# Expert layer of a multi-gate mixture of experts: seven block products of sums instead of eight

## The chip, the cores and the metric

One core of one Trainium2 chip runs the whole kernel. The metric is the device time of one execution in microseconds (us), less is better. All numbers are float32 at the inputs and at the output.

## The reference

Per token row b (2048 of them) with D = H = 1024, E = 8 experts, T = 4 tasks and towers of 512 units:

```python
expert_out = relu(einsum('bd,ehd->bhe', x, We))            # 8 products of 2048x1024 by 1024x1024
gate  = softmax(einsum('bd,ted->bet', x, Wg), axis=1)      # over the 8 experts, for each task
gated = einsum('bhe,bet->bht', expert_out, gate)           # weighted sum over the experts
h1    = relu(einsum('bht,tkh->bkt', gated, Wt1))           # 4 products of 2048x1024 by 1024x512
out   = einsum('bkt,tk->bt', h1, Wt2)
```

## The kernel before

The 2048 rows are worked in 4 chunks of 512 (4 tiles of 128 rows). In each chunk come 16 expert steps (8 experts x 2 column halves of 512) and then 4 tower steps. A step's right operand is a slab of 1024 x 512 weights, in two halves of 1 MB (`raw0`, `raw1`).

Every product keeps float32 accuracy by a split: high = the operand rounded to the fast type, low = operand - high, and high x high + high x low + low x high in one accumulator (`product`, L346). So a unit (one tile of 128 rows by 512 columns, inner length 1024) is 8 x 3 = 24 matmuls with 512 moving columns each, and a chunk has 64 expert units and 16 tower units.

Who does what for a step:
- SyncE (SP) loads the two halves of the next slab (`load`, L143) once `low_made` shows that the half is used up.
- ScalarE (ACT) makes `slab_high` (L258) in four pieces of 1024 elements a partition, when TensorE has done the step before last, and applies ReLU in place in the accumulators (L276).
- GpSimd (POOL) makes `slab_low = raw - slab_high` (L222), also in four pieces.
- VectorE (DVE) adds each unit into four task accumulators, `gated[i, t] += gate * z[i]` (L474, for expert 0 L472 without the sum). `gated` holds both column halves of a tile.

After the last expert the accumulators are turned for the towers: VectorE transposes 32x32 blocks (L484), SP writes a tile and task to `blocks` in DRAM (L152) and reads it back over other partitions (L160, four DMAs a block, of pieces of 1 KB) into a ring of four `gt_raw`; ScalarE and VectorE split it (`gt_high` L283, `gt_low` L490), TensorE does the tower unit, and `head` (L497) applies ReLU, multiplies by `wt2` and sums. While the towers run, the next chunk's x and first slab are loaded and split through the same `raw`. In the first chunk x lies in `gated`, and its low parts come from VectorE.

The gates are a product of `wg_split` with x (L381, L382: 16 matmuls of 512 columns a chunk, `gate_parts`), a fold by a small matmul (L390) and a softmax on VectorE.

Each engine's order is the order of the code, with semaphores between engines. Loops over chunks and experts are loops of the program.

## Time and profile before

| | |
|---|---|
| median of 3 runs | 1802.1 us (1798.61 to 1805.42) |
| profiled execution | span 1798.7 us, first to last instruction |
| TensorE matmul busy | 1771.4 us, 98% |
| VectorE busy | 936.7 us, 52% |
| GpSimd busy | 810.5 us, 45% |
| ScalarE busy | 542.1 us, 30% |
| DMA | 244.66 MB, mean 136 GB/s |

The profile gives no separate total for its own execution; its span lies 3.4 us under the median of the runs. Busy shares are means over stages: the expert steps and the tower steps load VectorE, GpSimd and the DMA engines differently. Matmul records overlap (one lasts 390 ns while the next starts 227 ns after it), so the pitch from start to start, not the duration, is the cost of a matmul.

### The profile page before, as it was taken

How to read it: one execution, taken by the hardware profiler on the slowest of the kernel's cores; microseconds unless marked ns; L12 is line 12 of the kernel's file. 1: busy time of each engine (PE TensorE's matmuls, PEld its weight loads, DVE VectorE, ACT ScalarE, POOL GpSimd, SP SyncE). 2: the span in 40 equal slices, each digit the busy share in tenths (PEclk: the TensorE clock that was granted, in tenths of full speed). 3: DMA queues.
4: the chain of work that ended last, by engine and by line, in shares of the span. 5: the costliest groups of instructions: out<-in, count | busy, mean ns of one | idle time of the engine just before them, and what ended most of it. 6: DMA issues, size and time to landing. Idle time of an engine off the chain costs nothing.

```text
span 1798.7 us, 21771 instructions
## 1 busy us (share of the span) xinstructions
PE 1771.4 (98%) x7776; PEld 1457.7 (81%) x7776; DVE 936.7 (52%) x1331; ACT 542.1 (30%) x662; POOL 810.5 (45%) x339
## 2 busy tenths in 40 slices
PE   7999999999999999999999999999999999999999
PEld 6888888877888888887788888888778888888877
DVE  4555445575345544567444455446744455445663
ACT  4222222234222222223422222222332222223232
POOL 5444444446544444444644444444474444444442
PEclk9999999999999999999999999999999999999999
DMA  5222332298332332239832222224973222222493
GB/s 213 94 93 98 104 101 96 97 305 274 107 102 96 104 103 94 93 116 298 257 107 105 95 93 93 93 93 144 303 229 116 94 93 93 93 93 93 149 299 113
DMA packets 71148, 244.66 MB, mean 136 GB/s; under 512 B 8032, under 2 KB 40928, under 8 KB 49888
## 3 DMA queue, kind: packets, MB, share of 16 engines
q1 hardware_dynamic: 71136, 244.51, 41.7%
q8 instruction: 6, 0.10, 0.0%
q14 instruction: 6, 0.05, 0.0%
HBM read 210.89 MB, written 33.59 MB: 136 GB/s over the span
## 4 chain that ended last, share of the span: by engine, by line
PE 43%; issue 34%; POOL 15%; DMA 5%; SPq 2%; DVE 1%; ACT 0%; POOLq 0%; ACTq 0%; DVEq 0%
PE z L349 14%; POOL slab_low L222 14%; PE z L351 14%; PE z L350 14%; DMA blocks<-gated 3%; SPq L160 1%; DMA raw<-x 1%; DMA raw<-wt 1%; POOL x_low L222 0%; DVE gt_low L490 0%; DVE gated L474 0%; ACT gt_high L283 0%; POOLq L243 0%; DMA gt_raw<-blocks 0%; PE parts_ps L382 0%
## 5 line engine op out<-in xcount | busy, mean ns | idle before, releaser
L222 POOL TENSOR_TENSOR slab_low<-raw,slab_high 128x1024 fp32r<-128x1024 f32 x320 | 775.1, 2457 | 929.6 <-ACT slab_high L258 929.5
L474 DVE SCALAR_TENSOR_TENSOR gated<-z,gate,gated 128x512 f32<-128x512 f32 x896 | 610.9, 745 | 582.7 <-ACT z L276 582.7
L349 PE MATMUL z<-slab_high,x_high 128*128 128x512 f32 x2048 | 798.2, 390 | 11.6 <-DVE wg_split L514 11.6
L350 PE MATMUL z<-slab_low,x_high 128*128 128x512 f32 x2048 | 797.6, 389 | 0.0
L351 PE MATMUL z<-slab_high,x_low 128*128 128x512 f32 x2048 | 797.4, 389 | 0.0
L349 PEld LDWEIGHTS z<-slab_high,x_high 128*128 128x128 f32 x2048 | 384.9, 188 | 91.8 <-issue 11.6
L350 PEld LDWEIGHTS z<-slab_low,x_high 128*128 128x128 f32 x2048 | 385.0, 188 | 80.0
L351 PEld LDWEIGHTS z<-slab_high,x_low 128*128 128x128 f32 x2048 | 384.9, 188 | 79.9
L276 ACT ACTIVATE z<-z 128x512 f32<-128x512 f32 x256 | 149.0, 582 | 958.8 <-PE z L351 958.8
L258 ACT ACTIVATE slab_high<-raw 128x1024 fp32r<-128x1024 f32 x320 | 313.3, 1049 | 48.9 <-PE z L349 23.5
L349 PE MATMUL z<-slab_high,gt_high 128*128 128x512 f32 x512 | 202.3, 395 | 12.3 <-DVE gt_low L490 12.1
L350 PE MATMUL z<-slab_low,gt_high 128*128 128x512 f32 x512 | 200.2, 391 | 0.0
L351 PE MATMUL z<-slab_high,gt_low 128*128 128x512 f32 x512 | 200.1, 391 | 0.0
L490 DVE TENSOR_TENSOR gt_low<-gt_raw,gt_high 128x1024 fp32r<-128x1024 f32 x64 | 99.8, 1560 | 63.6 <-ACT gt_high L283 63.4
L349 PEld LDWEIGHTS z<-slab_high,gt_high 128*128 128x128 f32 x512 | 96.5, 188 | 41.8 <-issue 22.2
L283 ACT ACTIVATE gt_high<-gt_raw 128x1024 fp32r<-128x1024 f32 x64 | 67.5, 1058 | 163.0 <-PE z L351 96.4
L351 PEld LDWEIGHTS z<-slab_high,gt_low 128*128 128x128 f32 x512 | 96.5, 189 | 20.3
L350 PEld LDWEIGHTS z<-slab_low,gt_high 128*128 128x128 f32 x512 | 96.4, 188 | 19.5
L472 DVE TENSOR_SCALAR gated<-z,gate 128x512 f32<-128x512 f32 x128 | 85.8, 743 | 50.4 <-ACT z L276 50.4
L497 DVE SCALAR_TENSOR_TENSOR z<-z,wt_all 128x512 f32<-128x512 f32 x64 | 44.1, 690 | 97.0 <-PE z L351 96.9
L484 DVE STREAM_TRANSPOSE gated<-gated 128x1024 f32<-128x1024 f32 (+1 forms) x80 | 81.2, 1023 | 1.1
L222 POOL TENSOR_TENSOR x_low<-raw,x_high 128x1024 fp32r<-128x1024 f32 x12 | 34.4, 2884 | 23.6 <-ACT x_high L258 23.6
(30 smaller groups left out, 92.5 us busy)
## 6 DMA issues: line engine op xcount, KB each, us to landing
raw<-we SPq DMA_DIRECT2D x127, 1024.0 KB, 5.1
raw<-wt SPq DMA_DIRECT2D x32, 1024.0 KB, 7.3
blocks<-gated SPq DMA_DIRECT2D x64, 512.0 KB, 4.5
gt_raw<-blocks SPq DMA_DIRECT2D x256, 128.0 KB, 4.7
raw<-x SPq DMA_DIRECT2D x6, 1024.0 KB, 10.0
gated<-x SPq DMA_DIRECT2D x4, 512.0 KB, 8.1
raw<-we SPq DMA_DIRECT2D x2, 512.0 KB, 6.5
wt_all<-wt SPq DMA_DIRECT2D x1, 1024.0 KB, 12.5
```

The lines of the kernel that those rows point to most:

```text
L222: return eng.tensor_tensor(low[:, q * KP:(q + 1) * KP, :], value, high[:, q * KP:(q + 1) * KP, :].bitcast(F32), ALU.subtract)
L258: return nc.scalar.activation(high[:, q * KP:(q + 1) * KP, :], value, ACT.Copy)
L276: nc.scalar.activation(z[i][:, :], z[i][:, :], ACT.Relu).then_inc(relu_made, 1)
L283: nc.scalar.activation(gt_high[u % 2][:, :, :].rearrange("p k (q i) -> p q k i", i=B), gt_raw[u % RING][:, :, :, :], ACT.Copy).then_inc(gt ...
L349: first = nc.tensor.matmul(z[i][:, :], left_high, right_high, start=(k == 0), stop=False)
L350: nc.tensor.matmul(z[i][:, :], left_high, right_low, start=False, stop=False)
L351: last = nc.tensor.matmul(z[i][:, :], left_low, right_high, start=False, stop=(k == KT - 1))
L472: last = nc.vector.tensor_scalar(acc, z[i][:, :], g, None, ALU.mult)
L474: last = nc.vector.scalar_tensor_tensor(out=acc, in0=z[i][:, :], scalar=g, in1=acc, op0=ALU.mult, op1=ALU.add)
L484: return nc.vector.transpose(part, part)
L490: nc.vector.tensor_tensor(gt_low[u % 2][:, :, :].rearrange(rows, i=B), gt_raw[u % RING][:, :, :, :], gt_high[u % 2][:, :, :].bitcast(F32). ...
L497: nc.vector.scalar_tensor_tensor(out=z[i][:, :], in0=z[i][:, :], scalar=0.0, in1=wt2_all[:, t, :], op0=ALU.max, op1=ALU.mult, accum_out=re ...
```

## The change

Two experts are now worked as a pair. With x of a chunk cut in four blocks (2 row halves x 2 halves of the inner length) and the weights of the two experts, for one column half, cut in four blocks (2 experts x 2 halves of the inner length), the 2x2 block product needs eight block products in the plain way. The Winograd form of Strassen's method makes it of seven, whose operands are sums of blocks:

- left operands: A11, A12, A22 and four sums S1 to S4 of x blocks, made once a chunk (`x_sum`, VectorE) and kept split in `left_high`, `left_low`;
- right operands, seven for each pair of experts and column half: W11, W21, W22, and T1 to T4, sums of weight blocks. In chunk 0 VectorE makes each T in place in `raw` (`spare_sum`, 128x2048 from two SBUF operands) and SP writes it to `spare` in DRAM; later chunks load it from there;
- the seven results are combined: two are copied from the accumulator by ScalarE (`copy_p1`, `copy_p5`, `copy_v`: three copies for each row tile), and VectorE adds them (`add_c11`, `add_c22`, `add_c12`); other sums come from accumulating a product on top of another in the same bank. Then ReLU and the weighting by the gates as before.

A chunk now has 8 steps of 7 products. A product is 2 row tiles x 12 matmuls of 512 columns. The rights go through rings of four (`raw`, `right_high`, `right_low`, 1 MB each). `pieces` sets GpSimd's instructions: two of 1024 elements in chunk 0 and for tower rights, one of 2048 otherwise.

The column halves are now the outer order: steps 0 to 3 do the first half of all experts, steps 4 to 7 the second. `gated` holds one half only. After step 3 it is turned and written to `blocks[0]`, after step 7 to `blocks[1]`. A tower unit is halved too: 32 jobs of 12 matmuls a chunk, two of them (kh = 0, 1) into one bank; what is read back is a block of 128x512 in pieces of 512 bytes, through a ring of four. `gate_parts` becomes 40 matmuls with 256 columns a chunk. All loops are written out, so the program is longer.

```diff
+            def load_after(c, n):
+                if c == 0 and RING <= n < EXPERT_RIGHTS + RING:
+                    s, j = (n - RING) // PRODUCTS, (n - RING) % PRODUCTS
+                    if j == W11:
+                        sp.wait_ge(spare_made, spares(s, T1))
+                    if j == T1:
+                        sp.wait_ge(spare_made, spares(s, T2))
+                    if j == T2:
+                        sp.wait_ge(spare_made, spares(s, T4))
+                    if j in SPARE:
+                        sp.wait_ge(spare_out[n % RING], spare_outs(s, j))
+                if n >= RING:
+                    sp.wait_ge(low_made, low(c, n - RING))
...
+                load(c, n)
...
+            def to_partitions(c, g):
+                t, kh, i = tower(g)
+                if kh:
+                    sp.wait_ge(second_out[t][i], (c + 1) * 16)
+                if g >= RING:
+                    sp.wait_ge(gt_low_made, gt(c, g - RING))
+                for q in range(P // B):
+                    sp.dma_start(gt_raw[i][q * B:(q + 1) * B, :, :, :].rearrange("h q k i -> h q (k i)"),
+                                 blocks[kh, i][:, t * N:(t + 1) * N].rearrange("(q h) (r c) -> r h q c", h=B, r=P // B)[q]
+                                 ).then_inc(gt_in[i], 16)
...
+            def expert_step(c, s):
+                half, last = s // PAIRS, s == STEPS - 1
+                add_c11(c, s, 0)
+                add_c11(c, s, 1)
+                if c == 0 and s == 0:
+                    softmax(0, bank_b[1][0])
+                for h in range(2):
+                    weigh(c, s, C11, h, bank_a[h])
+                if c == 0:
+                    spare_sum(s, T4)
+                    if not last:
+                        spare_sum(s + 1, T1)
+                add_c22(c, s, 0)
+                add_c22(c, s, 1)
+                for h in range(2):
+                    weigh(c, s, C22, h, bank_a[h])
+                if c == 0 and not last:
+                    spare_sum(s + 1, T2)
+                add_c12(c, s, 0)
+                add_c12(c, s, 1)
...
+                weigh(c, s, C12, 0, bank_e[0])
...
+                weigh(c, s, C12, 1, bank_e[1])
...
+                if c == 0 and not last:
+                    spare_sum(s + 1, T3)
+                for h in range(2):
+                    weigh(c, s, C21, h, bank_b[s % 2][h])
...
+            def spare_sum(s, j):
+                n = s * PRODUCTS + j
+                b = n % RING
+                dve.wait_ge(raw_in[b], loads(0, n))
+                if j == T1:
+                    dve.wait_ge(raw_in[(n - 2) % RING], loads(0, n - 2))
+                    nc.vector.tensor_tensor(raw[b][:, :, :], raw[b][:, :, :], raw[(n - 2) % RING][:, :, :],
+                                            ALU.subtract).then_inc(spare_made, 1)
```

VectorE in the expert steps. Before, in the loop over experts (`relu_made` is ScalarE's ReLU of a unit, `unit_read` the unit that this accumulator took before):

```order
L467 ISA [waits relu_made]
L474 ISA [waits unit_read]
L474 SCALAR_TENSOR_TENSOR gated<-z,gate,gated 128x512
L474 ISA
L474 SCALAR_TENSOR_TENSOR gated<-z,gate,gated 128x512
L474 ISA
L474 SCALAR_TENSOR_TENSOR gated<-z,gate,gated 128x512
```

Now, in chunk 0, from the weighting of C11 of step 1 on (L713 is the sum T4 of this step, L702 T1 and L706 T2 of the next, `raw_in` the landing of their operands):

```order
L719 TENSOR_TENSOR bank_a<-bank_a,term 128x512 [waits job_done,p1_copied] x2
L750 SCALAR_TENSOR_TENSOR gated<-bank_a,gate,gated 128x512 [waits bank_read,relu_made]
L750 SCALAR_TENSOR_TENSOR gated<-bank_a,gate,gated 128x512 x3
L750 SCALAR_TENSOR_TENSOR gated<-bank_a,gate,gated 128x512 [waits bank_read,relu_made]
L750 SCALAR_TENSOR_TENSOR gated<-bank_a,gate,gated 128x512 x3
L713 TENSOR_TENSOR raw<-raw 128x2048 [waits raw_in1]
L702 TENSOR_TENSOR raw<-raw 128x2048 [waits raw_in2,raw_in0]
L725 TENSOR_TENSOR bank_a<-bank_b,term 128x512 [waits bank_read,job_done,p5_copied] x2
```

VectorE's queue has two sums with landed operands as a condition between the weighting of C11 and the adds of C22.

SP in chunk 0. Before, in the loop over expert steps:

```order
L140 ISA [waits low_made]
L140 DMA raw<-we 128x2048
L147 REGISTER_ALU
L140 ISA [waits low_made]
L140 DMA raw<-we 128x2048
```

Now, one step's worth of chunk 0 (from the load of the next step's W11, which waits for the sum T4, to the next T2; `spare_out` is the landing of a written sum):

```order
L222 DMA raw<-we 128x2048 [waits low_made,spare_out2,spare_made]
L222 DMA raw<-we 128x2048 [waits low_made,spare_out3]
L244 DMA spare<-raw 128x2048 [waits spare_made]
L222 DMA raw<-we 128x2048 [waits low_made]
L222 DMA raw<-we 128x2048 [waits low_made,spare_out1]
```

The load of T1's block (the second but last row) is now behind two loads and a write of a sum on one queue.

SP in the towers, before and now (a read back of one block, and what stands before and after it):

```order
L152 DMA blocks<-gated 128x1024 [waits turned]
L160 DMA gt_raw<-blocks 32x4x256 [waits blocks_out3]
L160 DMA gt_raw<-blocks 32x4x256 x3
```

```order
L258 DMA blocks<-gated 128x512 [waits turned]
L267 DMA term<-blocks 32x4x128 [waits gt_low_made,second_out10]
L267 DMA term<-blocks 32x4x128 x3
```

There are twice as many of these, each of half the size (`term` is the memory of the ring `gt_raw`).

## Rows read from the trace of the kernel before

**Rows 1.** The page: span, busy time of each engine.
```profile
span 1798.7 us, 21771 instructions
PE 1771.4 (98%) x7776; PEld 1457.7 (81%) x7776; DVE 936.7 (52%) x1331; ACT 542.1 (30%) x662; POOL 810.5 (45%) x339
```

**Rows 2.** Waits of PE, whole span: us in total, times, longest.
```profile
PE z L349 <- DVE gt_low L490: 12.1, 14, 2.5
PE z L349 <- DVE wg_split L514: 11.6, 1, 11.6
```

**Rows 3.** Timeline of PE, expert step: start us, us, engine, line.
```profile
150.06 0.39 PE L349 MATMUL z<-slab_high,x_high 128*128 128x512 f32 x1
...
170.46 0.39 PE L349 MATMUL z<-slab_high,x_high 128*128 128x512 f32 x1
```

**Rows 4.** Timeline of PE, gate fold of chunk 0.
```profile
28.56 1.07 PE L390 MATMUL logits_ps<-fold,gated 64*128 64x32 f32 x8
29.56 0.50 PE L349 MATMUL z<-slab_high,x_high 128*128 128x512 f32 x1
```

**Rows 5.** Groups by line and form: busy, mean ns, idle before.
```profile
L258 ACT ACTIVATE slab_high<-raw 128x1024 fp32r<-128x1024 f32 x320 | 313.3, 1049 | 48.9 <-PE z L349 23.5 <-DMA raw<-we 17.2 <-DMA raw<-wt 8.2
...
L276 ACT ACTIVATE z<-z 128x512 f32<-128x512 f32 x256 | 149.0, 582 | 958.8 <-PE z L351 958.8
...
L484 DVE STREAM_TRANSPOSE gated<-gated 128x512 f32<-128x512 f32 x32 | 22.8, 712 | 1.1
```

**Rows 6.** Timeline of DVE and POOL, expert step (four instructions each).
```profile
150.28 2.73 DVE L474 SCALAR_TENSOR_TENSOR gated<-z,gate,gated 128x512 f32<-128x512 f32 x4 [2.71 <-ACT z L276]
151.21 9.50 POOL L222 TENSOR_TENSOR slab_low<-raw,slab_high 128x1024 fp32r<-128x1024 f32 x4 [12.24 <-ACT slab_high L258]
```

**Rows 7.** Timeline of DVE and POOL, towers of chunk 0.
```profile
365.84 1.18 DVE L490 TENSOR_TENSOR gt_low<-gt_raw,gt_high 128x1024 fp32r<-128x1024 f32 x1
...
393.45 10.55 POOL L222 TENSOR_TENSOR slab_low<-raw,slab_high 128x1024 fp32r<-128x1024 f32 x4 [10.63 <-ACT slab_high L258]
...
399.05 2.69 DVE L490 TENSOR_TENSOR gt_low<-gt_raw,gt_high 128x1024 fp32r<-128x1024 f32 x1 [2.63 <-ACT gt_high L283]
```

**Rows 8.** Timeline of SP and ACT, start: x in quarters of 512 KB.
```profile
0.75 0.40 SPq L201 DMA_DIRECT2D gated<-x  x1
...
5.18 1.06 ACT L258 ACTIVATE x_high<-gated 128x1024 fp32r<-128x1024 f32 x1 [3.15 <-DMA gated<-x]
...
10.48 1.06 ACT L258 ACTIVATE x_high<-gated 128x1024 fp32r<-128x1024 f32 x1 [0.49 <-DMA gated<-x]
...
13.00 1.06 ACT L258 ACTIVATE x_high<-gated 128x1024 fp32r<-128x1024 f32 x1 [0.23 <-DMA gated<-x]
```

**Rows 9.** DMA issues, whole span: count, KB each, us to landing.
```profile
raw<-we SPq DMA_DIRECT2D x127, 1024.0 KB, 5.1
blocks<-gated SPq DMA_DIRECT2D x64, 512.0 KB, 4.5
gt_raw<-blocks SPq DMA_DIRECT2D x256, 128.0 KB, 4.7
```

**Rows 10.** DMA issues, 372 to 440 us (towers of chunk 0).
```profile
gt_raw<-blocks SPq DMA_DIRECT2D x54, 128.0 KB, 6.6
```

**Rows 11.** Line L160: issue ns min/median/max.
```profile
L160 SPq DMA_DIRECT2D gt_raw<-blocks x256: 302/433/1532, 358.0 to 1768.9; - x128
```

**Rows 12.** Windows: us, busy of PE, PEld, DVE, ACT, POOL, PE clock, DMA share, GB/s.
```profile
372.00:440.00 68.00, 66.52 (x290) 53.77 (x290) 39.91 (x49) 27.00 (x27) 39.77 (x15) 1.00 1.00 308
...
600.00:700.00 100.00, 100.00 (x443) 82.81 (x442) 51.30 (x76) 25.80 (x34) 42.62 (x18) 1.00 0.31 105
...
1334.00:1338.00 4.00, 4.00 (x13) 3.10 (x12) 2.74 (x3) 2.00 (x2) 3.47 (x2) 0.59 0.37 86
```

**Rows 13.** Timeline of PE, end of chunk 2.
```profile
1325.66 0.49 PE L349 MATMUL z<-slab_high,gt_high 128*128 128x512 f32 x1 [1.70 <-DVE gt_low L490]
...
1333.55 0.52 PE L349 MATMUL z<-slab_high,gt_high 128*128 128x512 f32 x1 [2.18 <-DVE gt_low L490]
```

More of the change, by code:

```diff
@@ new lines, in high, with pieces, low, loads @@
+        def high(c, n):
+            return c * RIGHTS + n + 1
+        def pieces(c, n):
+            return 2 if c == 0 or n >= EXPERT_RIGHTS else 1
+        def low(c, n):
+            return sum(pieces(d, m) for d in range(c) for m in range(RIGHTS)) + sum(pieces(c, m) for m in range(n + 1))
+        LOADS = EXPERT_RIGHTS // RING + TOWER_RIGHTS // RING * (P // B)
+        def loads(c, n):
+            more = c + (n >= RIGHTS - 2 and c + 1 < CHUNKS) if n % RING >= 2 else 0
+            of_towers = max(0, (n - EXPERT_RIGHTS) // RING + 1) * (P // B - 1)
+            return (c * LOADS + n // RING + 1 + of_towers + more) * 16
@@ L208, in _, with load_x0 @@
+            def load_x0(kh, half):
+                rows = slice(half * HALF_ROWS, (half + 1) * HALF_ROWS)
+                sp.dma_start(gated[:, kh, :, rows], x[0, :, kh * KQ:(kh + 1) * KQ, rows]
+                             ).then_inc(x0_in[kh * 2 + half], 16)
+            load_x0(0, 0)
+            load(0, W11)
+            load_x0(1, 0)
+            load(0, W21)
+            load_x0(0, 1)
+            load_x0(1, 1)
+            load(0, T1)
+            load(0, T2)
             sp.dma_start(wg_raw, wg).then_inc(wg_in, 16)
-            for q in range(1, PIECES):
-                load_x0(q)
@@ L333, in _ @@
+            right_highs(0, W21)
+            left_highs(0, S1)
+            left_highs(0, S2)
+            left_highs(0, S3)
+            left_highs(0, S4)
+            left_highs(0, A22)
             act.wait_ge(wg_in, 16)
             nc.scalar.activation(wg_split[:, :, 0:GATES], wg_raw, ACT.Copy).then_inc(wg_high_made, 1)
-            for q in range(1, PIECES):
-                x0_highs(q)
-            slab_highs(0, 0, 0, halves=(1,))
-            with act.Fori(0, CHUNKS - 1) as c:
-                experts(c)
-                towers(c, last=False)
@@ new lines, in tower_unit @@
+            def tower_unit(c, g):
+                t, kh, i = tower(g)
+                n = EXPERT_RIGHTS + g // TILES
+                if i == 0:
+                    right_split(c, n)
+                pe.wait_ge(gt_low_made, gt(c, g))
+                if kh == 0:
+                    if t == 0:
+                        pe.wait_ge(bank_read, seen(c, STEPS - 1, C22, i) if i < 2 else seen(c, STEPS - 2, C21, i - 2))
+                    elif t == 1:
+                        pe.wait_ge(bank_read, seen(c, STEPS - 1, C12 if i < 2 else C21, i % 2))
+                    else:
+                        pe.wait_ge(bank_read, headed(c, t - 2, i))
+                product(tower_banks[t % 2][i], gt_high[i], gt_low[i], n % RING, kh == 0
+                        ).then_inc(job_done, 1)
@@ new lines, in add_c12, with weigh @@
+            def add_c12(c, s, h):
+                dve.wait_ge(v_copied, step(c, s, h))
+                dve.wait_ge(job_done, job(c, s, 5, h))
+                nc.vector.tensor_tensor(bank_e[h][:, :], bank_e[h][:, :], term[2 + h][:, :], ALU.add
+                                        ).then_inc(c12_added, 1)
+            def weigh(c, s, k, h, bank):
+                half, pair = s // PAIRS, s % PAIRS
+                i = h if k in (C11, C12) else 2 + h
+                e = 2 * pair + (k in (C12, C22))
+                opens = pair == 0 and k in (C11, C22)
+                dve.wait_ge(relu_made, relu(c, s, k, h))
+                if not opens:
+                    before = {C11: (s - 1, C12), C12: (s, C11), C22: (s - 1, C21), C21: (s, C22)}[k]
+                    dve.wait_ge(bank_read, seen(c, *before, h))
+                elif half:
+                    dve.wait_ge(first_out[i], (c + 1) * 16)
@@ L475, in add_expert @@
                                                               op0=ALU.mult, op1=ALU.add)
[L476 to L488 removed]
+                last.then_inc(bank_read, 1)
@@ L552 @@
+            spare_sum(0, T3)
+            gate_parts_copied(0, bank_b[1])
+            dve.wait_ge(wt2_in, 16)
+            for c in range(CHUNKS):
+                for s in range(STEPS):
+                    expert_step(c, s)
+                towers(c)
 def kernel(r_x, L0_rec_We, L0_rec_Wg, L0_rec_Wt1, L0_rec_Wt2):
```

863 lines of the change are left out of this document (542 added, 321 removed).

## The prediction

> **What bounds the kernel now.** I read the busy times first, then TensorE's own waits, then one expert step of the timeline, and last the towers. TensorE is busy for 98% of the span [rows 1], and in the whole span it waits only 11.6 us at the start and 12.1 us for `gt_low` [rows 2]. Inside an expert step matmuls start at an even pitch: from 150.06 to 170.46 us there are 90 of them, so 0.2267 us each [rows 3]. The kernel is bound by the number of matmuls. The other engines have air on average, but the change spends that air, so their durations matter more than their shares: a chunk's expert part will be set by whichever engine closes its loop last.
>
> **Matmuls removed.** Per chunk 64 units x 24 = 1536 expert matmuls become 8 x 7 x 24 = 1344; over 4 chunks 768 fewer, 768 x 0.2267 = -174.1 us. Towers keep 384 a chunk.
>
> **Gate product.** 16 matmuls of 512 columns (3.6 us a chunk) become 40 of 256. No row has 256 columns. Half of 0.2267 is 0.113 and is the floor; the eight fold matmuls of 32 columns start within 1.00 us, 0.125 each, a pace that their weight loads set [rows 4]; the ceiling is 0.2267. I take 0.125: 5.0 us, +1.4 a chunk, +5.5 in all (ends +3.6 and +21.8).
>
> **Start.** TensorE waits for the low part of `wg_split`, which now stands on VectorE behind four x sums and seven x lows. A 512 KB transfer lands at 5.18 us and later ones every (13.00 - 10.48) / 2 = 1.26 us [rows 8], so 2.52 us per MB. The last x block has 4 MB in all on the queue up to it: 5.2 + 7 x 1.26 = 14.0 us. Nine operations of 128x1024 with two SBUF operands follow, 1.18 us each [rows 7], some beside GpSimd, which adds waits (below) of some 3 us, then the low part: TensorE starts near 28.5 us, not 11.6: +17 (ends +14, +22).
>
> **Chunk 0.** Here the weight sums are made, and this is the part that decides. A step is 7 x 24 x 0.2267 = 38.1 us of TensorE. VectorE does 32 weightings and 6 adds, 2.73 / 4 = 0.68 us each [rows 6] (the adds have no row; one accumulator and one SBUF operand, as the weighting), 26.0 us, and four sums of 128x2048. Twice 1.18 is 2.36, less one start-up: 2.25 us. These have two SBUF operands, as `gt_low` has. `gt_low` takes 1.18 us alone, but 2.69 beside GpSimd, whose four instructions last 10.55 us there and 9.50 elsewhere [rows 6, 7]. The numbers fit one reading: `gt_low` waits until the running GpSimd instruction (2.4 us each) ends, then GpSimd waits for it. 393.45 + 3 x 2.375 = 400.6, plus 1.1 is 401.7, where it ended. So a sum costs 2.25 plus 0 to 2.4 of waiting; I take 1.0.
> The Trainium skill (GPSIMD Engine Reference, Key points) says that GpSimd shares its SBUF interfaces with VectorE and that instructions with two SBUF inputs contend. [...]
>
> VectorE's order now holds a wait that no engine can work around. Count from the end of the second C11 add: weighting C11 5.5; T4 until 8.7. Only then may SP load the next W11; behind it on the same queue come W21, the write of T4 and the load that the next T1 needs. A 1 MB transfer lands 5.1 us after its issue [rows 9] and three more take 3 x 2.52: T1's operand lands at 8.7 + 12.7 = 21.4, and VectorE stands idle for 12.7 us. Behind it are queued the adds of C22, which TensorE's seventh product waits for. GpSimd is idle by then, so T1 ends at 23.7; two adds 25.0; weighting C22 30.5; T2 33.7; adds 35.1; weighting C12 40.6; T3 43.8; weighting C21 49.3; adds of the next step 50.6. A step takes 50.6 us, against 38.1. GpSimd (14 x 2.375 + 4 x 2.25 = 42.3) and the DMA engines (11 MB x 2.52 = 28 us) are below that. ScalarE has 7 x 2.1 + 14 x 0.58 = 22.8 [rows 5].
> From TensorE's start at 28.5: two products 10.9, gate product 5.0, half a product 2.7, fold 1.0, half-speed start of the clock and softmax some 5: 53. Seven loops, 354, give 407; the 16 transposes between the column halves, 0.71 each [rows 5], stand in the loop: 11.4, 419; then T4 8.7, its high 2.1, its low 4.75 and the last product 5.4: 440. That is 411 us for 311 us of matmuls: +101. Ends: VectorE at its bare work (35.0, under 38.1), then only fill and drain remain, +10; every sum waiting 2.4 and a queue half as fast again, 60 us a step, +165. I take the middle since each of its terms is a row.
>
> **Chunks 1 to 3, experts.** The sums come ready from DRAM. GpSimd needs 7 x 4.75 = 33.3 of 38.1 us, VectorE 26.0, and a right operand is ready some 8 us ahead of its product (its slot's product ends, high 2.1, low 4.75, three products of 5.4 lie between). They hide. The 16 transposes after step 3 put VectorE 11.4 us later than its usual 8.4 us behind TensorE. The C11 adds of step 4 end 21.2 us into it instead of 11.7, then ReLU 0.6, high 2.1, low 4.75: 28.7, for a product due at 27.2. With the writes of `blocks[0]`, which stand on SP behind loads, I take 3 us a chunk, +9 (ends 0, +20).
>
> **Towers.** Jobs are half as long, the ring is still four. Before, a slot had 4 x 5.44 = 21.8 us; now 4 x 2.72 = 10.9. The loop: three of four issues of 0.43 [rows 11] 1.3, landing 4.7 over the run and 6.6 in busy towers [rows 9, 10], `gt_high` 0.58, `gt_low` 0.6 and 0 to 2.4 waiting, handovers 0.4: 8.6 to 10.5. It fits, barely, when nothing else is queued; a 1 MB load ahead costs 2.5. At the entry VectorE also has the last weightings and transposes to do. I take 8 us lost a chunk against 3.0 before: +20 (ends 0, +70). This takes in that a pair of 2 us waits dropped the clock to 1.2 GHz for some 3.5 us (granted 0.59 over 4 us), 1.6 us lost [rows 12, 13].
> The pieces read back shrink from 1 KB to 512 bytes. No row shows such a piece; bounds are half the time of a 1 KB piece and the same time, which would double the read time while the DMA engines already show a share of 1.00 at 308 GB/s [rows 12].
> The Trainium skill (DMA: Bandwidth & Descriptors, Why small descriptors are slow) gives about 3 extra cycles a packet beside one per 32 bytes. An estimate from it: 38 cycles for two pieces instead of 35 for one, 9% more, and the ring would stay closed. No run here shows this size.
>
> **The sum.** 1798.7 - 174.1 + 5.5 + 17 + 101 + 9 + 20 = 1777. The span lies 3.4 us under the median of the runs, so 1780.5 against 1802.1.
>
> **Rivals.**
> A, chunk 0 keeps TensorE's pace. For: VectorE's bare work, 35.0 us, and GpSimd's 42.3 are near 38.1; SP might have T1's load out earlier than I think. Against: the queue order, which is fixed. If only GpSimd's 42.3 binds, +34 instead of +101: 1714; if nothing does, +10: 1690.
> B, the tower ring binds; this is the slower side. For: DMA share 1.00 in the towers [rows 12], twice the pieces, twice the SP issues of 0.43 us (128 a chunk, 55 of 87 us). Against: landings of 4.7 over the run, and the first four blocks are written long before. With pieces as dear as those of 1 KB I put the landing at 8.6: loop 12.5, eight rounds of 1.6 more and the entry, 20 a chunk instead of 8: 1828. Slower than before by 0.5% it gets from a loop of 11.9, a landing of 8.0.
> C, VectorE and GpSimd share their port finely, so a sum takes 2.25 x 2.69 / 1.18 = 5.1 us whenever GpSimd runs. For: 2.69 alone would read so. Against: the end times above. Three of four sums a step meet GpSimd, +1.9 each: 56.3 a step, +40: 1820.
>
> **How the numbers follow.** Forecast 0.50, with its own range 1755 to 1805 (3 us a step on seven loops, 5 us a chunk in the towers); A 0.17, B 0.18, C 0.08, the rest 0.07 for mixed losses on the slow side. That the matmuls are not saved is no case, since the count is in the code. About 0.5%, 9 us, is what a measurement of this kernel tells from no change: below 1793 is faster. Of the forecast 0.37 lies there, with A 0.17 and a little: 0.55. Same takes 0.12 of the forecast and the edges of B and C: 0.18. Slower the rest: 0.27. The range 1695 to 1835 leaves out half of A's lower case and the worst of B.
>
> **What would show it.** In chunk 0 VectorE idles some 12 us a step before L702, released by a DMA into `raw`, and the step's period is near 50 us; in chunks 1 to 3 it is 38.1. TensorE's first matmul near 28.5 us. Tower jobs: 32 in 87 us plus some 8. If L702 hardly waits, or a chunk 0 step is near 38 or 42, A holds; if TensorE waits for `gt_low` over 15 us a chunk, B; if L702, L706, L710 and L713 average over 4.5 us, C.

## The result: 1904.7 us, slower by 5.8%

The changed kernel takes 1904.7 us (median of 4 runs, 1903.33 to 1910.89) beside 1800.4 us for the kernel before in the same session. The ratio is 1.058, with a 95% interval of 1.055 to 1.061. The prediction was 1780.5 us with a range of 1695 to 1835: wrong in sign, and the time lies 70 us above the range. The profiled execution, the slowest of the four, has a span of 1909.1 us.

The page of the changed kernel, to be read beside [rows 1]: span, busy time, and the DMA issues that bear on the prediction (count, KB each, us to landing).

```profile
span 1909.1 us, 19403 instructions
PE 1666.5 (87%) x7104; PEld 1357.8 (71%) x7104; DVE 1255.5 (66%) x1685; ACT 821.7 (43%) x866; POOL 1296.7 (68%) x372
...
PE bank_b L524 9%; PE bank_b L526 9%; PE bank_b L528 9%; DMA term<-blocks 5%; PE bank_e L524 5%; PE bank_e L526 5%; PE bank_e L528 5%; DVE gt_low L765 4%; DVE gated L750 3%; SPq L267 3%; PE bank_a L524 2%; PE bank_a L528 2%; PE bank_a L526 2%; ACT right_high L402 2%; DVE gated L759 2%
...
raw<-we SPq DMA_DIRECT2D x128, 1024.0 KB, 5.7
...
spare<-raw SPq DMA_DIRECT2D x32, 1024.0 KB, 9.1
...
term<-blocks SPq DMA_DIRECT2D x512, 64.0 KB, 3.4
```

TensorE has 672 fewer matmuls, as the code says. At full pace they are worth 168.6 us (174.1 less the 5.5 that the gate product adds), but the busy time fell by 105 only: part of the matmuls now come at the lower level of the clock (mean granted clock 0.944, against 0.999 before). TensorE was busy for 98% of the span before, and is now for 87%. The line that begins with `PE bank_b L524 9%`, the chain of work that ended last, names who has most of the rest: DMA reads of `blocks` into `term`, `gt_low`, and SP's queue at L267, which issues those reads. All three belong to the towers.

The waits of the whole span, to be read beside [rows 2] (us in total, times, longest):

```profile
ACT gt_high L441 <- DMA term<-blocks: 244.0, 70, 19.5
...
DVE raw L702 <- DMA raw<-we: 103.4, 7, 15.3
...
PE bank_b L524 <- ACT term L431: 93.7, 11, 19.6
...
PE bank_a L524 <- issue: 34.6, 6, 13.3
...
PE bank_b L524 <- DVE wg_split L860: 29.7, 1, 29.7
...
PE bank_b L524 <- DVE bank_a L725: 13.7, 7, 3.2
```

The start (29.7 us) and the seven idle stretches of VectorE ahead of L702 were foreseen. Where TensorE would wait in chunk 0 was not: the prediction had its seventh product wait for the adds of C22 (L725), which took 13.7 us in all; what took 93.7 is the fifth product, which waits for ScalarE's copy of V (L431, `copy_v`). Nor was the first row foreseen: ScalarE stands 244 us before `gt_high`, waiting for blocks to be read back.

The same span cut into stages at TensorE's matmuls: the towers of a chunk begin at the end of its last expert matmul, the experts at the start of their first. "Forecast" adds up the prediction's own terms: 440 to the end of chunk 0's experts; 8 x 38.1 + 3 for the experts of a chunk; 87 of tower jobs, 5 of gate matmuls (not in the last) and 8 lost for its towers.

| stage | forecast | measured |
|---|---|---|
| chunk 0, experts | 440 | 464.4 |
| chunks 1, 2, 3, experts | 308 each | 310.8, 309.7, 309.7 |
| chunks 0, 1, 2, towers | 100 each | 137.9, 133.9, 135.1 |
| chunk 3, towers | 95 | 107.6 |
| sum | 1759 | 1909.1 |

(The sum on record was 1777, since it started from the time of before, which holds 18 us of other small losses.) Of the 150 us between the two columns, 120 arose in the towers, 24 in the experts of chunk 0 and 6 in the other experts. So there were two questions for the chip: is chunk 0 held up by what I said, and what is lost in the towers?

**Chunk 0.** VectorE's timeline from one C11 add (L719) to the next, start and duration:

```profile
158.70 1.28 DVE L719 TENSOR_TENSOR bank_a<-bank_a,term 128x512 f32<-128x512 f32 x2
160.03 5.36 DVE L750 SCALAR_TENSOR_TENSOR gated<-bank_a,gate,gated 128x512 f32<-128x512 f32 x8
165.30 3.98 DVE L713 TENSOR_TENSOR raw<-raw 128x2048 f32<-128x2048 f32 x1
184.38 2.29 DVE L702 TENSOR_TENSOR raw<-raw 128x2048 f32<-128x2048 f32 x1 [15.10 <-DMA raw<-we]
...
193.21 4.11 DVE L706 TENSOR_TENSOR raw<-raw 128x2048 f32<-128x2048 f32 x1
...
203.85 2.73 DVE L710 TENSOR_TENSOR raw<-raw 128x2048 f32<-128x2048 f32 x1
...
211.78 1.28 DVE L719 TENSOR_TENSOR bank_a<-bank_a,term 128x512 f32<-128x512 f32 x2
```

The step is 53.1 us (forecast 50.6), the idle time 15.1 (12.7), the four sums average 3.28 us (3.25). VectorE's loop is the one that was drawn. Over the whole of chunk 0 the seven loops, with the transposes, took 383.6 us for the 365.6 drawn. The last step cost 10 more. It has no T1 to make, so VectorE comes to the adds of C22 early and stands there:

```profile
450.60 0.70 DVE L725 TENSOR_TENSOR bank_a<-bank_b,term 128x512 f32<-128x512 f32 x1 [8.19 <-issue]
```

TensorE's fifth product had started only at 445.04, after 10.06 us of waiting for the copy at L431.

The stretch ahead of the loops was 4 us shorter than drawn.

**Towers of chunk 1.** First SP's queue and ScalarE at the entry, then TensorE's waits. The number in brackets is the idle time ahead of the row.

```profile
893.89 18.14 SPq L212 DMA_DIRECT2D raw<-wt  x16
912.08 9.44 SPq L267 DMA_DIRECT2D term<-blocks  x20
...
918.06 0.63 ACT L441 ACTIVATE gt_high<-term 128x512 fp32r<-128x512 f32 x1 [12.60 <-DMA term<-blocks]
...
919.51 0.77 PE L524 MATMUL bank_a<-right_high,gt_high 128*128 128x512 f32 x1 [6.41 <-issue]
927.16 0.50 PE L524 MATMUL bank_a<-right_high,gt_high 128*128 128x512 f32 x1 [2.19 <-DVE gt_low L765]
...
997.97 0.76 PE L524 MATMUL bank_e<-right_high,gt_high 128*128 128x512 f32 x1 [5.83 <-issue]
```

```profile
918.72 0.69 DVE L765 TENSOR_TENSOR gt_low<-term,gt_high 128x512 fp32r<-128x512 f32 x1 [9.24 <-ACT gt_high L441]
...
997.18 0.69 DVE L765 TENSOR_TENSOR gt_low<-term,gt_high 128x512 fp32r<-128x512 f32 x1 [7.46 <-ACT gt_high L441]
```

The two waits of TensorE that are put down to "issue" are waits for `gt_low` as well: it ends at 919.41 and at 997.87, and the matmuls start 0.10 us later each time. At the entry SP issues the loads of six tower rights, 24 DMAs, before the first read back; the 16 in the row are the last four rights. Each right waits until GpSimd has read the buffer's last content, so the queue is held until 912.08; the blocks it then reads were complete long before. The same queue later carries 2 MB of the next x, and a tower right which waits for all the left lows, each ahead of read backs that are ready. The clock pays too: behind the wait of 6.41 us the matmuls start 0.43 us apart, not 0.227. In the window of these towers (us, busy of PE, PEld, DVE, ACT, POOL, PE clock, DMA share, GB/s), beside an expert stretch:

```profile
610.72:724.96 114.24, 114.24 (x506) 94.59 (x505) 75.44 (x115) 61.92 (x63) 96.94 (x22) 1.00 0.56 193
905.00:1050.00 145.00, 118.78 (x482) 93.80 (x481) 93.52 (x114) 46.55 (x56) 70.73 (x25) 0.89 0.66 182
```

The three expert steps between 610.72 and 724.96 are 38.08 us apart, for 38.1 forecast.

Over the four tower stages together TensorE was idle for 105 us and busy for 409, where their matmuls take 363 at full pace. So of the 151 us beyond the bare products about 105 are waits, and 46 are busy time beyond full pace, for the most part at the lower level of the clock.

### The profile page after: what moved, and what is told of

It reads as the page before. It is cut to its first block, busy times and chain, and to the rows that moved or that the text cites. A ratio compares the mean times of both kernels' runs of the same rounds, so it can differ in the third digit from the quotient of the medians.

```text
span 1909.1 us, 19403 instructions
## 1 busy us (share of the span) xinstructions
PE 1666.5 (87%) x7104; PEld 1357.8 (71%) x7104; DVE 1255.5 (66%) x1685; ACT 821.7 (43%) x866; POOL 1296.7 (68%) x372
## 4 chain that ended last, share of the span: by engine, by line
PE 49%; DVE 12%; DMA 5%; SPq 4%; ACT 3%; POOL 3%; issue 2%; DVEq 0%; ACTq 0%
PE bank_b L524 9%; PE bank_b L526 9%; PE bank_b L528 9%; DMA term<-blocks 5%; PE bank_e L524 5%; PE bank_e L526 5%; PE bank_e L528 5%; DVE gt_low L765 4%; DVE gated L750 3%; SPq L267 3%; PE bank_a L524 2%; PE bank_a L528 2%; PE bank_a L526 2%; ACT right_high L402 2%; DVE gated L759 2%
## 5 line engine op out<-in xcount | busy, mean ns | idle before, releaser
L375 POOL TENSOR_TENSOR right_low<-raw,right_high 128x1024 fp32r<-128x1024 f32 (+1 forms) x344 | 1234.7, 3607 | 577.6 <-ACT right_high L402 576.8
L402 ACT ACTIVATE right_high<-raw 128x2048 fp32r<-128x2048 f32 x256 | 488.6, 1911 | 182.3 <-DVE raw L713 47.6
L524 PE MATMUL bank_b<-right_high,left_high 128*128 128x512 f32 x1024 | 412.1, 402 | 137.0 <-ACT term L431 93.7
L526 PE MATMUL bank_b<-right_low,left_high 128*128 128x512 f32 x1024 | 408.9, 399 | 0.0
L528 PE MATMUL bank_b<-right_high,left_low 128*128 128x512 f32 x1024 | 408.2, 399 | 0.0
L524 PEld LDWEIGHTS bank_b<-right_high,left_high 128*128 128x128 f32 x1024 | 199.0, 194 | 186.0 <-issue 137.3
L750 DVE SCALAR_TENSOR_TENSOR gated<-bank_a,gate,gated 128x512 f32<-128x512 f32 x384 | 257.0, 742 | 0.7
L526 PEld LDWEIGHTS bank_b<-right_low,left_high 128*128 128x128 f32 x1024 | 199.3, 195 | 41.7
L524 PE MATMUL bank_e<-right_high,left_high 128*128 128x512 f32 x512 | 199.3, 389 | 0.0
L526 PE MATMUL bank_e<-right_low,left_high 128*128 128x512 f32 x512 | 199.2, 389 | 0.0
L528 PE MATMUL bank_e<-right_high,left_low 128*128 128x512 f32 x512 | 199.2, 389 | 0.0
L725 DVE TENSOR_TENSOR bank_a<-bank_b,term 128x512 f32<-128x512 f32 x64 | 44.0, 697 | 231.4 <-issue 179.9
L524 PE MATMUL bank_b<-right_high,gt_high 128*128 128x512 f32 x256 | 103.7, 405 | 14.2 <-DVE gt_low L765 14.1
L524 PEld LDWEIGHTS bank_e<-right_high,left_high 128*128 128x128 f32 x512 | 96.1, 188 | 20.1
```

The source lines that it names most:

```text
L375: nc.gpsimd.tensor_tensor(right_low[b][:, k:k + some, :], raw[b][:, k:k + some, :], right_high[b][:, k:k + some, :].bitcast(F32), ALU.subtract
L402: nc.scalar.activation(right_high[n % RING][:, :, :], raw[n % RING][:, :, :], ACT.Copy).then_inc(high_made, 1)
L524: nc.tensor.matmul(bank[:, :], lhs_high[:, k, :], right_high[b][:, k, :], start=opens and k == 0, stop=False, skip_group_check=not opens)
L526: nc.tensor.matmul(bank[:, :], lhs_high[:, k, :], right_low[b][:, k, :], start=False, stop=False, skip_group_check=not opens)
L528: last = nc.tensor.matmul(bank[:, :], lhs_low[:, k, :], right_high[b][:, k, :], start=False, stop=k == KQ - 1, skip_group_check=not opens)
L725: nc.vector.tensor_tensor(bank_a[h][:, :], bank_b[s % 2][h][:, :], term[h][:, :], ALU.add).then_inc(c22_added, 1)
```

## The experiments

Twelve kernels. "The changed kernel" is the one of 1904.7 us. Times are medians of two runs unless said otherwise, and differences are to the changed kernel unless said otherwise. The runs were taken in several sessions, in which the kernel before read 1799.2 to 1805.6 us, so a difference between sessions is good to some 6 us. The period of a chunk is read from the first operation of the softmax (`top`, one in each chunk), between chunks 1 and 3, halved: 445.9 us before (chunks 0 to 3, by three), 444.8 in the changed kernel. Less 309 us of experts it leaves the tower stage.

### 1. What the sums of chunk 0 cost

```diff
-                            spare_to_dram(0, T1)
...
-                    spare_sum(s, T4)
...
-                if c and j in SPARE:
-                    at = s * 4 + SPARE[j]
-                    sp.dma_start(to, spare[at * P:(at + 1) * P, :]).then_inc(raw_in[b], 16)
-                    return
```

> Leaves out the weight sums T1 to T4 and their writes: the blocks as they landed take their place, in every chunk. Theory 1 (VectorE's wait for the landing of T1's block, behind two loads and a write on SP's queue, sets the period of chunk 0's steps): a step of chunk 0 falls from 52 us to the 38.1 of the later chunks, 7 steps x 14 and some fill, about 105 us less, 1800. Rival (chunk 0 is slow for another cause, the first landing of everything or the clock): a step stays above 45 us, above 1855.

Measured 1784.5 us, 120 less. The steps of chunk 0 are 38.1 us:

```profile
127.70 0.70 DVE L697 TENSOR_TENSOR bank_a<-bank_a,term 128x512 f32<-128x512 f32 x1 [0.61 <-PE bank_a L506]
...
165.78 0.70 DVE L697 TENSOR_TENSOR bank_a<-bank_a,term 128x512 f32<-128x512 f32 x1 [0.61 <-PE bank_a L506]
```

Nearly all of the gain lies in chunk 0: the softmax of chunk 1 comes 115 us earlier (478.9 for 594.1), and the later period is 441.8, for 444.8. Chunk 0 has no other large loss.

### 2 and 3. The next x, and the read backs, each left out

```diff
-                    load_x(c + 1, 0)
-                    load_x(c + 1, 1)
...
-                        left_lows(c + 1)
...
-                        left_highs(c + 1, g - 12)
...
-                        x_sum(c + 1, S1 + g - 9)
```

> Leaves out loading, summing and splitting x of chunks 1 to 3: the left operands of chunk 0 are used in all. Theory 2 (in the towers SP's queue is held by the load that waits for the lows of the next x, and VectorE and GpSimd by its sums and lows; the blocks read back are late for that): 15 to 25 us less for each of three chunks, about 1850. Rival (the ring of read backs is late by itself, through its small pieces and landings): under 5 us a chunk, above 1895.

```diff
             def to_partitions(c, g):
-                t, kh, i = tower(g)
...
+                pass
```

> Leaves out reading the turned blocks back from DRAM (the splits work on what the ring holds); the writes stay. Theory 2: the entry of the towers and the gaps behind the x load shrink, about 25 us a chunk, 1810; what is left is VectorE's and GpSimd's x work. Rival (VectorE's queue, its two-operand instructions beside GpSimd, is what ends last in the towers): under 10 us a chunk, above 1870.

In the second the waits of SP for the ring's buffers go with the reads, and ScalarE waits in SP's place. Measured 1863.2 us (41 less, period 428.3) and 1813.3 us (8 runs; 91 less, period 419.5). So the read backs and the waits that SP makes for them cost some 23 us a chunk, though one lands 3.4 us after its issue.

### 4. Both left out at once

> Part left out: both at once, the loading, subtracting and splitting of the next chunk's x (the left operands of chunk 0 serve all chunks) and the reading back of gt_raw (the split works on whatever lies in the buffers). Alone, the first gave 41 us and the second 91 us against the changed kernel. Theory (the reads' waits and the x work are two different losses in one stage, both on SP's queue): the gains add, 1904.7 - 132 = 1773 us, between 1765 and 1785. Rival A (the x work costs only because ready reads stand behind it): most of the 41 us is already in the 91 us, 1805 to 1815. Rival B (each hides a part of the other, as when TensorE would wait for either): under 1760. With both gone a tower stage should last 87 us of products and 5 us of gate matmuls plus at most 8 us, and the granted clock there should be 0.97 or more.

Measured 1778.1 us (one run): 127 less, for 132 by addition. The period is 407.1 us. The tower stage of chunk 1 runs from the first row below to the last, 98.4 us:

```profile
871.87 0.39 PE L506 MATMUL bank_a<-right_high,gt_high 128*128 128x512 f32 x1
...
970.23 0.39 PE L506 MATMUL bank_b<-right_high,left_high 128*128 128x512 f32 x1
```

and in its window the clock is 1.00:

```profile
865.00:965.00 100.00, 96.28 (x441) 78.63 (x440) 81.25 (x103) 37.79 (x45) 48.78 (x17) 1.00 0.51 155
```

This is the 100 us of the forecast. The tower stage that I forecast is the one without the queue's two streams, the next x with its sums and splits, and the read backs with their waits: together these cost 35.5 us a stage (133.9 less 98.4). The gains nearly add, so the two are different losses, and neither hides behind the other.

### 5. The entry of the towers

```diff
-                        if n < EXPERT_RIGHTS + 6:
+                        if n < EXPERT_RIGHTS + 4:
...
                 to_partitions(c, 4)
                 second_to_dram(c, 0, 0)
+                load_after(c, EXPERT_RIGHTS + 4)
+                load_after(c, EXPERT_RIGHTS + 5)
```

> SP issues the loads of the tower rights 60 and 61 behind the read back of block 4 instead of ahead of that of block 0. Theory 2a (the entry of the towers is late because the first read backs stand behind a load that waits for GpSimd, and ScalarE then stands before ReLU and everything else): TensorE's wait at the entry, 6.4 us (13.3 in chunk 0), and some of the clock's fall go: 8 us a chunk, about 1873. Rival (the entry is late because of VectorE's own work): under 2 us a chunk, above 1897.

Measured 1879.1 us, 26 less, 6.4 a chunk. TensorE's wait at the entry of chunk 1's towers, 6.41 us before, is gone; the first tower matmul follows the last expert matmul without idle time:

```profile
906.41 0.39 PE L526 MATMUL bank_a<-right_high,gt_high 128*128 128x512 f32 x1
```

Over the four entries the wait fell from 32.5 us to 6.0, all of it in chunk 0. No byte and no instruction was taken away; only the order on SP's queue differs. That shows the cause of this share.

### 6. The rest of SP's order

```diff
-                    load_x(c + 1, 0)
-                    load_x(c + 1, 1)
                 to_partitions(c, 7)
                 second_to_dram(c, 0, 2)
+                    load_x(c + 1, 0)
                 to_partitions(c, 8)
                 second_to_dram(c, 0, 3)
+                    load_x(c + 1, 1)
...
-                    if g == 20 or g == 23:
+                    if g == 23 or g == 25:
```

(The last two lines are the loads of the last two tower rights. Their splits on ScalarE and the loads of the next chunk's first three rights move two read backs later as well.)

> As the run with the entry changed, and the loads of the next x each stand one or two read backs later, the loads of rights 62 and 63 stand before read backs 23 and 25 instead of 20 and 23, their splits on ScalarE two later. Theory 2b (SP holds ready read backs behind loads that wait for the lows of x): the wait of 5.8 us before unit 20 goes and the towers of chunks 0 to 2 lose 8 to 10 us less again: about 1845. Rival (the x sums and lows themselves on VectorE and GpSimd delay the units): no more than 3 us a chunk better than the entry alone.

Measured 1869.9 us: 9 less than experiment 5, where the two expectations lie 28 apart (1873 and 1845). Missed. The waits that were aimed at went, the 5.83 us of the row at 997.97 among them, and another grew in their place, from 10.3 us in experiment 5 (whole span of TensorE):

```profile
PE bank_a L551 <- DVE bank_a L777: 24.8, 3, 8.9
```

Work pushed later in the stage met the gate product at its end, which needs VectorE's last reductions (L777, `head`), once in each chunk that has a next one.

### 7. Why these reductions are late

```diff
             def pieces(c, n):
-                return 2 if c == 0 or n >= EXPERT_RIGHTS else 1
+                return 2 if c == 0 or n >= EXPERT_RIGHTS or n < 4 else 1
```

In the changed kernel the last `gt_low` of a chunk stand beside GpSimd's one-piece low halves of the next chunk's first rights:

```profile
1023.75 4.49 DVE L765 TENSOR_TENSOR gt_low<-term,gt_high 128x512 fp32r<-128x512 f32 x1
...
1028.77 4.46 DVE L765 TENSOR_TENSOR gt_low<-term,gt_high 128x512 fp32r<-128x512 f32 x1
...
1022.97 9.72 POOL L375 TENSOR_TENSOR right_low<-raw,right_high 128x2048 fp32r<-128x2048 f32 x2 [1.51 <-ACT right_high L402]
```

GpSimd's two end at 1022.97 + 9.72 / 2 = 1027.83 and at 1032.69; the two `gt_low` end at 1028.24 and 1033.23, each within one bare length of that (0.65 us; the 1.2 below is the length of one of 128x1024).

> Only GpSimd's low halves of the first four right operands of chunks 1 to 3 go in two instructions of 128x1024 instead of one of 128x2048. Theory (VectorE's gt_low subtraction, of 1.2 us alone, waits for the end of GpSimd's running instruction, so that it lasts 4.4 to 4.5 us beside one of 4.6 us): the four long gt_low of each chunk fall to 2.4 to 2.9 us, TensorE's waits behind them lose about 4 us a chunk, 1904.7 - 12 = 1893 us. Rival (the port is shared byte by byte, and the gt_low are long for their number of bytes or their waits): they stay at 4.4 us or more, 1905 us within 5.

Measured 1894.7 us (4 runs): 10 less, for 12 expected. The ratios to the kernel before, each in its own session, do not overlap: 1.047 to 1.053 here, 1.055 to 1.061 for the changed kernel. The two `gt_low` answer to these:

```profile
1019.06 2.25 DVE L765 TENSOR_TENSOR gt_low<-term,gt_high 128x512 fp32r<-128x512 f32 x1
1021.84 2.25 DVE L765 TENSOR_TENSOR gt_low<-term,gt_high 128x512 fp32r<-128x512 f32 x1
```

Same bytes on both engines, and less than half the wait: beyond the bare 0.65 us it falls from 3.8 us to 1.6 with the length of one GpSimd instruction. The reading of the port in the prediction holds. The Trainium skill (SBUF — State Buffer, "SBUF: two separate sides") says it outright: the pair of ports that VectorE and GpSimd share is an exclusive lock for a whole instruction. The trace agrees, 4.5 us beside pieces of 4.9 and 2.25 beside those of half that size.

### 8. T1's sum moved behind the adds of C22

```diff
                     spare_sum(s, T4)
-                    if not last:
-                        spare_sum(s + 1, T1)
...
                 if c == 0 and not last:
+                    spare_sum(s + 1, T1)
                     spare_sum(s + 1, T2)
```

> VectorE makes T1 of the next step after the adds and weighting of C22 instead of ahead of them; all else stays. Theory 1: the 14.6 us of idle time before T1 are filled by 6.6 us of that work, so a step of chunk 0 takes some 45 us instead of 52: 45 to 50 us less, 1858. Rival (TensorE's own chain or the DMA queue sets the period): the step stays at 50 or more, above 1890.

Measured 1882.7 us, 22 less for 45 to 50 expected; the step is 48.1 us, not 45. VectorE no longer waits for T1's block but still stands 7.7 us, now for TensorE, which stands for ScalarE's copy of V:

```profile
169.00 0.70 DVE L725 TENSOR_TENSOR bank_a<-bank_b,term 128x512 f32<-128x512 f32 x1 [7.75 <-issue]
...
161.34 1.91 ACT L402 ACTIVATE right_high<-raw 128x2048 fp32r<-128x2048 f32 x1 [6.04 <-DVE raw L713]
163.15 1.06 ACT L431 ACTIVATE term<-bank_b 128x512 f32<-128x512 f32 x2
...
163.88 0.77 PE L524 MATMUL bank_b<-right_high,left_high 128*128 128x512 f32 x1 [7.69 <-ACT term L431]
```

ScalarE's split of T4 waits for its sum, and the copy behind it, whose operand is ready, waits along. This wait stood in the changed kernel too, where VectorE's idle time covered it in all steps but the last.

### 9. The copies of V ahead of the split of T4 as well

```diff
-                    right_highs(c, at + 2)
+                    if c:
+                        right_highs(c, at + 2)
                     copy_v(c, s, 0)
                     copy_v(c, s, 1)
+                    if c == 0:
+                        right_highs(c, at + 2)
```

> T1 later on VectorE, as tried, and in chunk 0 ScalarE copies the fourth product's bank (copy_v) ahead of the split of T4 instead of behind it. Theory 1b (once T1 is later, TensorE's fifth product waits for copy_v, which stands behind a split that waits for the sum T4): a step of chunk 0 goes from 48.2 us to 42 or 43, where GpSimd and VectorE share their port: about 1845. Rival (loads set the period): the step stays at 47 or more, above 1875.

Measured 1873.5 us, 9 less than experiment 8, for 38 expected. Missed again. The step is 46.4 us. TensorE's wait for the copy falls from 81.2 to 35.1 us in the whole span, but VectorE's sums meet ScalarE's queue again: the splits at L402 still wait for them (62.9 us for T1's in experiment 8).

```profile
ACT right_high L402 <- DVE raw L705: 61.9, 8, 16.8
...
PE bank_b L527 <- ACT term L431: 35.1, 10, 11.7
```

### 10. The sums without their writes

```diff
-                sp.dma_start(spare[at * P:(at + 1) * P, :],
-                             raw[b][:, :, :].rearrange("p k n -> p (k n)")).then_inc(spare_out[b], 16)
...
-                    if j in SPARE:
-                        sp.wait_ge(spare_out[n % RING], spare_outs(s, j))
```

> Part left out: the 32 writes of the weight sums to DRAM, and with them the waits of a buffer's next load for its write; VectorE still makes the sums in chunk 0, and chunks 1 to 3 load a plain block in the place of each sum, so their traffic is the same. It parts the 120 us that went with sums and writes together. Theory (a step of chunk 0 is a loop of the sum of T4, SyncE's loads queued behind it, their landing, the sum of T1; the write takes a place among them in SyncE's queue and on the DMA engines): the idle time of VectorE ahead of T1's sum falls from 15 to about 11 us, the step from 52.5 to 49 us, seven times, and 1904.7 - 27 = 1878 us. Rival A (the DMA engines carry what they can in chunk 0, 11 MB in a step): with 7 MB the step falls to 42 us or less, 1904.7 - 74 = 1830 us or less. Rival B (the writes lie beside other work): the step stays over 52 us, 1900 us or more.

Measured 1887.1 us (one run), 18 less, step 49.8 us:

```profile
174.37 4.03 DVE L694 TENSOR_TENSOR raw<-raw 128x2048 f32<-128x2048 f32 x1 [10.12 <-DMA raw<-we]
```

The idle time falls by 5 us, of which 1.7 return: the sum that now begins earlier takes 4.03 us beside GpSimd, for 2.29. Between the rivals it decides. The 4 MB of writes a step are worth 3 us of 53, and the DMA engines' share over a step is 0.42 without them and 0.63 with them. So the changed kernel's chunk 0 is no case of full DMA engines: it is held up by the order of waits.

### 11. Orders joined, and the gate weights first

Experiments 6 and 9 with the load and split of `wg` moved ahead of the x sums.

```diff
             load_x0(1, 0)
+            sp.dma_start(wg_raw, wg).then_inc(wg_in, 16)
...
             load(0, T1)
             load(0, T2)
-            sp.dma_start(wg_raw, wg).then_inc(wg_in, 16)
```

> All of these together, and the gate weights loaded and split ahead of the x sums, so that TensorE starts at some 14 us. Theories 1 and 2 add up: -60 (chunk 0), -60 (towers), -9 (start of the first step's third product): about 1775, under the kernel before. If the losses hide behind each other it stays above 1800.

Measured 1829.4 us (4 runs; ratio to before 1.015, interval 1.011 to 1.019). TensorE starts at 15.9 us instead of 29.7, but then waits for the next operands: the first expert matmul behind the gate fold comes at 45.7 instead of 51.6, so 6 us of the 14 are kept. Missed by 54 us. TensorE again waits 26.4 us for the last reductions ahead of the gate product (three times 8.8), because three of the low halves of experiment 7 stand in a row:

```profile
952.27 4.63 DVE L771 TENSOR_TENSOR gt_low<-term,gt_high 128x512 fp32r<-128x512 f32 x1 [1.63 <-ACT gt_high L444]
957.44 4.39 DVE L771 TENSOR_TENSOR gt_low<-term,gt_high 128x512 fp32r<-128x512 f32 x1
962.37 4.42 DVE L771 TENSOR_TENSOR gt_low<-term,gt_high 128x512 fp32r<-128x512 f32 x1
...
951.80 14.44 POOL L378 TENSOR_TENSOR right_low<-raw,right_high 128x2048 fp32r<-128x2048 f32 x3 [2.88 <-ACT right_high L405]
```

### 12. The same with two pieces, and C22's ReLU first in chunk 0

```diff
-                    right_highs(c, at + 3)
+                    if c:
+                        right_highs(c, at + 3)
                     for h in range(2):
                         act.wait_ge(c22_added, step(c, s, h))
                         relu_of(bank_a[h]).then_inc(relu_made, 1)
+                    if c == 0:
+                        right_highs(c, at + 3)
```

> The full computation. Over the version that measured 1829.4 us (SP's order at the tower entry, loads of x later, gate weights split first, T1's difference after the second product's weighting, ScalarE's copies of V ahead of the split of T4) it has two edits: the two-piece low halves of the next chunk's first four rights, and, in chunk 0, the ReLU of C22 ahead of the split of the next step's first block. Theory: the three waits of 8.9 us for VectorE's last reduction before the gate parts fall to 4 us (15 us in all), the other gt_low waits lose 2 us a chunk, and chunk 0 wins 1 to 3 us a step: 1829 - 15 - 6 - 14 = 1794 us, between 1780 and 1812. Rival (the DMA engines, at 9 tenths busy in the last two thirds of a step of chunk 0, set its 46.3 us, and the first waits of the gate parts only move to another engine): 1820 to 1830.

Measured 1815.0 us (7 runs; ratio 1.007, interval 1.004 to 1.009), for 1794 expected. Those three waits fell from 26.4 to 13.4 us:

```profile
PE bank_a L557 <- DVE bank_a L783: 13.4, 3, 4.5
```

The step of chunk 0 is still 46.4 us, so the second edit brought nothing there. It moved the wait back to where it was in the changed kernel, ahead of T1's sum; in experiment 9 it had been 1.10 us:

```profile
212.35 4.04 DVE L711 TENSOR_TENSOR raw<-raw 128x2048 f32<-128x2048 f32 x1 [6.71 <-DMA raw<-we]
```

From the end of T4's sum to this landing it is 14.7 us, as in the changed kernel (15.1). Whether SP's order or the traffic sets it in this version was not tested: the DMA engines' share is 0.63 over this step and 0.80 in its last 28 us.

By stages the towers now take 133.7, 117.5, 118.9 and 100.7 us, 44 less than in the changed kernel, and the experts of chunk 0 end at 414.2 us, 50 earlier. The best version of the change is still 0.7% slower than the kernel before. It has 90 us back of the 104 that the change had lost.

## Why the prediction was wrong

- **Matmuls, -174.1 us: held** where TensorE is undisturbed: steps are 38.08 us apart. Behind waits the clock takes part of it back (64 us in the whole span).
- **Gate product, 0.125 us a matmul: held**, 0.120 in the timeline at the higher level of the clock.
- **Start, 28.5 us: held**, 29.7. Experiment 11 shows that it was queue order too: 15.9 with the weights first, of which 6 us reached the third product.
- **Experts of chunks 1 to 3, +9: nearly held**, stages of 309.7 to 310.8 us for 308, so +16, inside its ends of 0 to 20. (By the prediction's own terms a right operand is ready 9.4 us ahead of its product, not 8; nothing hung on it.)
- **Chunk 0, +101: VectorE's loop right, size short by 24 us**, 18 in the seven loops and 10 in the last step, less 4 ahead of them. In the loops the idle time before L702 was 15.1 us for 12.7, since the operand lands 3.0 us later than drawn (184.4 against 181.4 from the same start), and that seven times. Every transfer after the first was priced at the 2.52 us of a read; one of them is the write of T4's sum, and writes to DRAM land after 9.1 us. Without the writes a step is 3.3 us shorter (experiment 10). The 10 us of the last step are a path that the prediction did not have: ScalarE's copy of V stands behind its split of T4, and TensorE's fifth product behind the copy. Rival A fell in the first trace, by its own signs (15.1 us ahead of L702, a step of 53.1), and experiment 1 shows the other side: only without sums do the steps keep 38.1 us. Rival C fell in the first trace, 3.28 us a sum for its 5.1, and by experiment 7.
- **Towers, +20 ("I take 8 us lost a chunk against 3.0 before"): this step failed.** The loss was 41.9 us in chunk 1 (133.9 less 87 and 5), and 120 us more than forecast over the four, about +140 in all. The upper end of +70 was short as well. I had judged the towers by the ring: a slot of 10.9 us, a loop of 8.6 to 10.5, "it fits, barely, when nothing else is queued". Something else is always queued. I counted for it 2.5 us for a 1 MB load and did not list SP's order in this stage, as I had done for chunk 0: 24 loads that wait for GpSimd ahead of the first read back, x ahead of the eighth, and two tower rights, the first behind all left lows. Before, each job had 5.44 us of TensorE and the slot 21.8 us, and only 12.1 us of waits for `gt_low` were left in the whole span [rows 2]; halving the jobs doubled the read backs on the queue and halved the time that hides each. Experiment 4 shows the stage at 98.4 us once both streams are gone, experiment 5 that order alone is worth 6.4 us a chunk, experiment 7 that a further 3 or so is the lock, at a place where I had allowed 2.4 us of waiting and it was 3.8, because GpSimd's pieces for the rights of chunks 1 to 3 are twice as long.
- **Rival B was right that the towers would starve, for another reason.** Its sign was that TensorE waits for `gt_low` for over 15 us a chunk. In chunk 1 it waits 9.9 us by the rows that name `gt_low`, and 22.1 with the two of 6.41 and 5.83 us that ended with it. But B put the slowness on landings of 8.0 us or more through smaller pieces, and they landed after 3.4 us, faster than the 128 KB reads before [rows 9]; its 1828 us, too, is 77 short. The Trainium skill's account (DMA: Bandwidth & Descriptors, "Why small descriptors are slow"), from which I had estimated 9% more time, is not contradicted. The size of pieces was not the issue; standing in line was.

What of the tower loss remains open: experiments 5, 6 and 7 recover about 45 us of 120 by addition, and 44 together in experiment 12. The rest goes with the streams (experiment 4), but I did not part landing time, issue time and the work of the next x in it. Half speed is part of each wait's price: the clock is 0.89 over 905 to 1050 us in the changed kernel, 1.00 in experiment 4, and busy time beyond full pace makes up 46 of the 151 us over the bare products.

## What to carry to other kernels

When a change shortens the jobs of a stage, list everything that stands on the same in-order queue in that stage, with what each entry waits for, before any landing time is compared with a slot; the ring's own loop is only a lower bound. An in-order engine that is given a wait for new work holds back all ready work behind it (SP at the towers' entry, ScalarE's copy behind its split), and mending one place shows the next: of the 28 and 38 us that I expected from the reorderings of experiments 6 and 9, 9 and 9 came. Keep GpSimd's instructions short where VectorE's two-input work is on the path.

## What the runs showed of the hardware

- VectorE's subtraction of two SBUF operands of 128x512, 0.65 us bare, took 4.4 to 4.6 us beside GpSimd instructions of 4.8 us and 2.25 us beside those of half the size. Before, at twice the columns, it was 1.18 and 2.69 [rows 7].
- A 64 KB read in 512-byte pieces landed 3.4 us after its issue (median of 512), SP needing 0.47 us for each (20 in 9.44 us).
- A 1 MB write of a sum to DRAM landed after 9.1 us, a 1 MB read of weights after 4.8 to 5.7 us, each a median among other traffic.
- After a wait of 6.4 us TensorE's matmuls came at the lower of the clock's two levels, 1.2 GHz, 0.43 us apart instead of 0.227; a stage with such waits had a granted clock of 0.89.
